# An attention stage in slots of one head, with its copies on ScalarE and GpSimd

### Which function is being tuned?

```python
qkv = (x @ Wqkv + bqkv).reshape(B, L, 3, n_heads, head_dim)
q, k, v = (qkv[:, :, 0], qkv[:, :, 1], qkv[:, :, 2])
scores = jnp.einsum('bqhd,bkhd->bhqk', q, k) / math.sqrt(head_dim)
bias = -jnp.abs(pos[None, :] - pos[:, None]).astype(jnp.float32)
scores = scores + slopes[None, :, None, None] * bias[None, None]
probs = jax.nn.softmax(scores, axis=-1)
out = jnp.einsum('bhqk,bkhd->bqhd', probs, v).reshape(B, L, D)
...
y = jnp.einsum('gtec,egch->gth', combine, expert_out)
```

### Which lines change?

The two query-score units of a block and its four key-score tiles are laid out as four slots. A slot holds one head's key tile and, interleaved with it matmul by matmul, the other head's half of a query unit. Each slot signals ScalarE on its own, and waits for one bank only. Which half of the keys a query unit takes is chosen so that units with a correction at the diagonal meet key tiles with one, and the query unit's ranges come in the other order. The query scores run 10 units ahead instead of 8. The copy of the output goes from VectorE to ScalarE; the sum of the expert rows goes from VectorE (two operations) to GpSimd (four operations), with the gather one pair ahead. The output and its sums are stored together. The table of the corrections is loaded once. The queue issues a pair's maxima and then the load for three pairs ahead, where it loaded four ahead after the pair had ended.

```diff
-LEAD = 8
+LEAD = 10
...
-        tri_k = [m.sb(f"tri_by_key{s}", [P, 2, P], BF16) for s in range(RING)]
+        tri_k = m.sb("tri_by_key", [P, SLOPES, 2, P], BF16)
...
-        part = m.sb("moe_part", [P, D])
+        part = [m.sb(f"moe_part{k}", [P, D]) for k in range(2)]
...
-        STACK_LOADS = 16 * 13
+        STACK_LOADS = 16 * 12
         MAX_LOADS = 16 * 8
-        STORES = 16 * 8
-        TABLES = 16 * (1 + 2 * RING)
+        STORES = 16 * 4
+        TABLES = 16 * (2 + 2 * RING)
...
+            sp.dma_start(tri_k[:].rearrange("p h a q -> p (h a q)"), w["tri_by_key"]).then_inc(tables_loaded, 16)
...
-                sp.dma_start(tri_k[s][:].rearrange("p a q -> p (a q)"),
-                             w["tri_by_key"][bass.ds(slope_of(p), 1)].rearrange("o p q -> (o p) q")).then_inc(stack_loaded[s], 16)
...
-                        sp.dma_start(o_dram[bass.ds(p * 2 * HD + h * HD, HD), cols], osb[s % 2][at:at + HD, :]).then_inc(o_stored[s % 2], 16)
-                        sp.dma_start(s_dram[bass.ds(p * 2 + h, 1), cols], osb[s % 2][at + HD:at + HD + 1, :]).then_inc(o_stored[s % 2], 16)
+                        sp.dma_start(o_dram[bass.ds(p * 2 + h, 1), :, cols].rearrange("o r t -> (o r) t"), osb[s % 2][at:at + HD + 1, :]
+                                     ).then_inc(o_stored[s % 2], 16)
...
-            for p in range(RING):
+            for p in range(RING - 1):
                 load(p, p)
                 if p == 1:
                     maxima(0, 0)
@@ -1531,9 +1530,9 @@
             def body(p, s, turn, more=2):
                 if more:
                     maxima(p + 1, (s + 1) % RING)
-                if not isinstance(p, int):
-                    sp.wait_ge(pv_done, p * QT + QT + 2)
-                    load(p + RING, s)
+                if not isinstance(p, int) or p + RING - 1 < PAIRS:
+                    sp.wait_ge(pv_done, p * QT + 2)
+                    load(p + RING - 1, (s + RING - 1) % RING)
...
             def gather(t, s):
-                pool.wait_ge(rows_used, t + 1)
...
+            def add_expert_rows(t, s):
+                for k in range(2):
+                    pool.wait_ge(gathered[k][s], t // 2 * 16 + 16)
+                    nc.gpsimd.tensor_scalar(part[k][:], rows[k][s][:], route["gate"][:, column(t, k)], None, ALU.mult).then_inc(weighted, 1)
+                pool.wait_ge(weighted, 2 * t + 2)
+                nc.gpsimd.tensor_tensor(part[0][:], part[0][:], part[1][:], ALU.add).then_inc(first_added, 1)
+                pool.wait_ge(first_added, t + 1)
+                nc.gpsimd.tensor_tensor(X[:, bass.ds(t, 1), :].rearrange("p o d -> p (o d)"), X[:, bass.ds(t, 1), :].rearrange("p o d -> p (o d)"),
+                                        part[0][:], ALU.add).then_inc(rows_used, 1)
+                pool.wait_ge(rows_used, t + 1)
+
+            gather(0, 0)
+
             def body(p, s, turn, more=2):
-                gather(p, s % 2)
+                if more:
+                    gather(p + 1, (s + 1) % 2)
+                add_expert_rows(p, s % 2)
                 if more:
                     pool.wait_ge(pv_done, p * QT + 2)
                     stage(p + 1, (s + 1) % 2)
 
-            over_pairs(pool, body)
+            for p in range(PAIRS):
+                body(p, p % RING, p // RING, PAIRS - 1 - p)
...
+        def unit_of(u):
+
+            qb, n = u // 2, u % 2
+            kb = (qb - LEAD // 2) % QT
+            return qb, (qb // 4 + kb // 4 + n) % 2
...
-            return out
+            return out[::-1]
...
-            def first(p, s, u):
-
-                qb, half = u // 2, u % 2
-                pe.wait_ge(s1_read, reusable(p * UNITS + u))
-                for n, (side, a, b) in enumerate(first_ranges(qb, half)):
-                    for h in range(2):
-                        tile = head_rows(h, 0, FIRST_ROWS)
-                        last = T.matmul(ps[:, 2 * half + h, a - half * 512:b - half * 512], qs[s][tile, qb * P:(qb + 1) * P].bitcast(F22),
-                                        ks[s][tile, side, a:b].bitcast(F22), start=n == 0, stop=True, skip_group_check=True)
-                if half == qb // 4:
-                    for part_no in range(2):
-                        for h in range(2):
-                            tile = head_rows(h, 0, ROW_TILE)
-                            after = slice(part_no * ROW_TILE, P)
-                            last = T.matmul(ps[:, 2 * half + h, qb % 4 * P + after.start:qb % 4 * P + P], tri_q[tile, part_no, :],
-                                            tri_k[s][tile, part_no, after], start=False, stop=True, skip_group_check=True)
-                last.then_inc(s1_done, 1)
+            def query_major(p, u, h, step):
+
+                s, (qb, half) = p % RING, unit_of(u)
+                bank = ps[:, 2 * (u % 2) + h, :]
+                ranges, diagonal = first_ranges(qb, half), half == qb // 4
+                if step < len(ranges):
+                    side, a, b = ranges[step]
+                    tile = head_rows(h, 0, FIRST_ROWS)
+                    mm = T.matmul(bank[:, a - half * 512:b - half * 512], qs[s][tile, qb * P:(qb + 1) * P].bitcast(F22),
+                                  ks[s][tile, side, a:b].bitcast(F22), start=step == 0, stop=True, skip_group_check=True)
+                elif diagonal and step >= 2:
+                    tile = head_rows(h, 0, ROW_TILE)
+                    at, after = qb % 4 * P, slice((step - 2) * ROW_TILE, P)
+                    mm = T.matmul(bank[:, at + after.start:at + P], tri_q[tile, step - 2, :], tri_k[tile, slope_of(p), step - 2, after],
+                                  start=False, stop=True, skip_group_check=True)
+                if h == 0 and step == (3 if diagonal else len(ranges) - 1):
+                    mm.then_inc(s1_done, 1)
...
-            def second(p, s, kb, half):
-
-                u = (kb * 2 + half) * 2
-                banks = [SCORE_BANKS[(u + h) % 3] for h in range(2)]
-                pe.wait_ge(exp_ready, score_free(p, u + 1))
-                for n, (side, a, b) in enumerate(second_ranges(kb, half)):
-                    for h in range(2):
-                        tile = head_rows(h)
-                        last = T.matmul(ps[:, banks[h], a - half * 512:b - half * 512], ks[s][tile, side, kb * P:(kb + 1) * P].bitcast(F22),
-                                        qs[s][tile, a:b].bitcast(F22), start=n == 0, stop=True, skip_group_check=True)
-                if half == kb // 4:
-                    for part_no in range(2):
-                        for h in range(2):
-                            tile = head_rows(h, 0, ROW_TILE)
-                            before = slice(0, (part_no + 1) * ROW_TILE)
-                            last = T.matmul(ps[:, banks[h], kb % 4 * P:kb % 4 * P + before.stop], tri_k[s][tile, part_no, :],
-                                            tri_q[tile, part_no, before], start=False, stop=True, skip_group_check=True)
-                last.then_inc(s2_done, 1)
...
+            def key_major(p, u, step):
+
+                s, kb, half, h = p % RING, u // 4, u // 2 % 2, u % 2
+                bank = ps[:, SCORE_BANKS[u % 3], :]
+                ranges, diagonal = second_ranges(kb, half), half == kb // 4
+                if step < len(ranges):
+                    side, a, b = ranges[step]
+                    tile = head_rows(h)
+                    mm = T.matmul(bank[:, a - half * 512:b - half * 512], ks[s][tile, side, kb * P:(kb + 1) * P].bitcast(F22),
+                                  qs[s][tile, a:b].bitcast(F22), start=step == 0, stop=True, skip_group_check=True)
+                elif diagonal and step >= 2:
+                    tile = head_rows(h, 0, ROW_TILE)
+                    at, upto = kb % 4 * P, slice(0, (step - 1) * ROW_TILE)
+                    mm = T.matmul(bank[:, at:at + upto.stop], tri_k[tile, slope_of(p), step - 2, :], tri_q[tile, step - 2, upto],
+                                  start=False, stop=True, skip_group_check=True)
+                if step == (3 if diagonal else len(ranges) - 1):
+                    mm.then_inc(s2_done, 1)
+
+            def first(p, u):
+
+                pe.wait_ge(s1_read, reusable(p * UNITS + u))
+                for step in range(4):
+                    query_major(p, u, 1, step)
+                    query_major(p, u, 0, step)
...
-                second(p, s, kb, 0)
-                for d, u in ahead(kb, more):
-                    if u == 0:
-                        pe.wait_ge(stack_loaded[(p + d) % RING], ((p + d) // RING + 1) * STACK_LOADS)
-                    first(p + d, (p + d) % RING, u)
-                second(p, s, kb, 1)
+                units = ahead(kb, more)
+                for half in range(2):
+                    if units:
+                        d, u = units[half]
+                        if u == 0:
+                            pe.wait_ge(stack_loaded[(p + d) % RING], ((p + d) // RING + 1) * STACK_LOADS)
```

(95 more changed lines are left out.)

### What did one profiled run look like?

The page is one execution under the profiler, slowest core; times in us unless marked ns, Lnnn a source line. Parts: engine busy times, 40 slices in busy tenths (PEclk is TensorE's granted clock), DMA queues, the critical chain, the costliest instruction groups (busy, mean ns, idle before and its releaser), DMA issues. The chain is left out here.

```text
span 1960.6 us, 36442 instructions
## 1 busy us (share of the span) xinstructions
PE 1672.6 (85%) x11472; PEld 1029.0 (52%) x11473; DVE 1168.4 (60%) x1727; ACT 851.1 (43%) x1613; POOL 316.3 (16%) x512
## 2 busy tenths in 40 slices
PE   4697999999996996738799389999999999999946
PEld 3464666666665885613799234444444444444415
DVE  4673222222223775663556279989989899899713
ACT  2321222222223331303444037777777777777730
POOL 1201121211213440010640101111111111111100
PEclk9998999999998997869899669999999999999978
DMA  5440111111112121138353334444444434444126
GB/s 157 154 147 24 43 45 45 45 45 43 48 38 84 56 62 57 60 117 305 121 170 106 77 57 74 81 83 83 78 76 74 73 73 82 84 81 79 21 70 209
DMA packets 108936, 168.04 MB, mean 86 GB/s; under 512 B 22852, under 2 KB 69956, under 8 KB 108460
## 3 DMA queue, kind: packets, MB, share of 16 engines
q1 hardware_dynamic: 98284, 137.87, 27.2%
q0 software_dynamic: 10560, 28.85, 6.4%
HBM read 119.59 MB, written 46.55 MB: 85 GB/s over the span
## 5 line engine op out<-in xcount | busy, mean ns | idle before, releaser
L1698 ACT ACTIVATE prob<-ps_attn 128x512 f32<-128x512 f32 x1024 | 555.9, 595 | 251.4 <-PE ps_attn L1642 182.4
L1724 DVE TENSOR_REDUCE top<-ps_attn 128x2 f32<-128x1024 f32 x512 | 601.1, 1219 | 89.1 <-PE ps_attn L1618 59.8
L1635 PE MATMUL ps_attn<-q_stack,k_stack 54*128 54x512 f32 (+3 forms) x1408 | 260.1, 410 | 43.6 <-ACT prob L1698 12.3
L1635 PEld LDWEIGHTS ps_attn<-q_stack,k_stack 54*128 54x128 f32 x1408 | 118.2, 185 | 312.3 <-ACT prob L1698 268.5
L1655 PE MATMUL ps_attn<-prob,v_stage 128*32 128x512 f32 x2048 | 274.5, 608 | 0.2 <-ACT prob L1698 0.2
L1611 PE MATMUL ps_attn<-k_stack,q_stack 52*128 52x512 f32 (+3 forms) x1408 | 215.8, 383 | 43.4 <-DMA tri_by_key<-in_tri_by_key 32.0
L1293 DVE TENSOR_TENSOR hidden<-silu,ps_routed 128x512 f32<-128x512 f32 x72 | 49.5, 688 | 214.1 <-PE ps_routed L1221 214.1
L1611 PEld LDWEIGHTS ps_attn<-k_stack,q_stack 52*128 52x128 f32 x1408 | 129.4, 193 | 65.7 <-DMA tri_by_key<-in_tri_by_key 32.5
L1221 PE MATMUL ps_routed<-wg,rows_t 128*128 x288 | 137.5, 600 | 1.2 <-ACT rows_t L1260 0.7
L1230 PE MATMUL ps_routed<-wd,hidden_t 128*128 x576 | 136.2, 379 | 1.0 <-DVE hidden_t L1298 1.0
L1221 PE MATMUL ps_routed<-wu,rows_t 128*128 x288 | 135.6, 593 | 0.0
(11 more groups left out here) (282 smaller groups left out, 2494.3 us busy)
## 6 DMA issues: line engine op xcount, KB each, us to landing
k_stack<-k_dram SPq DMA_DIRECT2D x192, 128.0 KB
y_rows_dram<-y_rows SPq DMA_DIRECT2D x72, 128.0 KB, 1.7
xn_rows_dram<-xn_stage SPq DMA_DIRECT2D x64, 128.0 KB, 1.7
wi_raw<-in_wi SPq DMA_DIRECT2D x8, 1024.0 KB, 5.6
wo_raw<-in_wo SPq DMA_DIRECT2D x8, 1024.0 KB
q_dram<-qk_part SPq DMA_DIRECT2D x16, 512.0 KB, 3.6
k_dram<-qk_part SPq DMA_DIRECT2D x16, 512.0 KB, 4.4
q_stack<-q_dram SPq DMA_DIRECT2D x64, 128.0 KB
```

Source lines behind the costliest of these rows:

```text
L1635: last = T.matmul(ps[:, banks[h], a - half * 512:b - half * 512], ks[s][tile, side, kb * P:(kb + 1) * P].bitcast(F22), qs[s][tile, a:b].bi ...
L1698: nc.scalar.activation(prob[kb % 2][:, c, :], ps[:, SCORE_BANKS[u % 3], :], ACT.Exp, scale=UNIT[c % 2]).then_inc(exp_ready, 1)
L1724: V.reduce_max(top[:, half, :, qb], ps[:, 2 * half:2 * half + 2, :], AX.X).then_inc(s1_read, 1)
```

### How long did it take before?

| what | value |
|---|---|
| median of 3 runs (lowest to highest) | 1967.91 us (1966.39 to 1972.24) |
| the profiled execution's own time | 1962.41 us |
| its span | 1960.6 us |
| busy over the span: PE, DVE, ACT, POOL | 1672.6, 1168.4, 851.1, 316.3 us |
| 1300 to 1450 us (attention): PE, DVE, ACT, POOL busy | 142.03, 136.10, 114.15, 16.37 us |
| granted clock in that stretch, DMA share | 1.00, 0.45 |

### Faster or slower?

New time over old: 1.0092, so slower.

The kernel got slower: 1984.65 us, the median of seven runs (1980.03 to 1988.23), where the kernel before took 1966.97 us in seven runs beside it. The ratio is 1.0092, with a 95% interval of 1.0071 to 1.0112; 1904 us had been forecast.

What follows compares the result with a forecast made beforehand. A TensorE-ScalarE ring set the pace; without it the fullest engine, VectorE, binds, with TensorE and ScalarE nearly full. 32 x (22.8 - 20.8) = 64 us less gave 1904 us, between 1880 and 1942 us.

Steps and rivals of the forecast that it cites:

- about 1 us a pair that VectorE loses: Attention: moving the sum of the expert rows off VectorE saves it an estimated 1 us a pair.
- the fullest: Attention: VectorE, with 18.6 us of maxima a pair, binds once the ring doesn't; it needs about 19.5 us.
- the ring of TensorE and ScalarE: Attention: the two engines wait for each other over three banks, 2.80 us a block; slots of one head stop it binding.
- a block takes 2.6 us: Attention: a key block falls from 2.80 us to about 2.6, three nearly full engines not reaching any one's bound.
- The forecast of 20.8 us a pair: Attention: a pair of heads takes 20.8 us after the change, at about 2.6 us a block.
- 22.8 us a pair: Attention: the time of a pair before the change, as used in the sum 32 x (22.8 - 20.8).
- 64 were forecast: Attention, 32 pairs: 32 x (22.8 - 20.8) = 64 us less, the whole predicted gain.
- the new order keeps the loads off the path: Attention's queue: with its new order the loads stay off the path that sets the pace; no separate size given.
- the seam's wait: Between pairs in the attention: a little time beyond 8 x 2.80 = 22.4 us, which the earlier maxima take away.
- Start and end: Outside the attention's pairs: the start and the output projection stay as they are, no change in time.
- The way to a slower kernel that the prediction named: Attention: TensorE waits for VectorE's and ScalarE's banks within one slot; block 2.9 us, kernel 1994 us; chance of slower 0.08.

### Why was the prediction wrong?

**The main cause of the slower time is the sum of the expert rows on GpSimd.** The prediction booked it as about 1 us a pair that VectorE loses, and put at nothing what it costs VectorE that GpSimd works beside it. With the sum alone put back on VectorE, and its gather in the order of before, the changed kernel took 1962.16 us instead of 1984.65, 22.5 us less; with the queue and the stores of before in both kernels, the same step was worth 38.4 us. Two additions of GpSimd fell on the two operations with which VectorE turns the maxima at a pair's end; those took 590 and 569 ns in the mean instead of 175, and 56 of the 62 of them ended within 0.05 us of an addition. That keeps VectorE 0.8 us longer from the scores, once in each pair, on the engine that the prediction itself had named the fullest; 32 x 0.8 is about 26 us, an estimate from these durations, near the 22.6 us by which the 32 pairs shortened (746.5 to 723.9 us). The Trainium skill, in GPSIMD Engine Reference, Specifications, says that GpSimd shares its interfaces to SBUF with VectorE, with contention for VectorE's instructions that run in a two-port performance mode or have two inputs in SBUF. By that rule, the trace agrees: the two operations with two inputs were held up, the reductions out of PSUM took 1220 ns as before.

That the operations were stretched by the meeting is shown: with GpSimd's sum held back until the maxima were turned they took 175 ns again. But that kernel took 1976.54 us, so only 8.1 of the 22.5 us came back. The shift had also moved the gather to where the load starts, and the longest wait for a stack grew from 2.5 to 4.1 us; whether this kept the rest isn't shown, and the meeting's share by itself stays unmeasured.

**The step of the block.** The prediction expected that slots of one head dissolve the ring of TensorE and ScalarE and that a block takes 2.6 us. The mechanism was right in part, and mis-sized: the block went from about 2.80 us to 2.71 to 2.77, a gain of some 0.6 us in eight blocks and not of 2.0 us a pair. Four slots go round between two products with V, on three banks, so the fourth waits for the first one's exponential, and the product of 1.00 us stands behind it: 0.54 + 0.65 + 0.53 + 1.00 = 2.72 us. That this ring sets the block fits the trace, but no run broke it. The forecast of 20.8 us a pair, 8 x 2.6, also left nothing for the pair's seam, where one pair's maxima end and the next pair's stack is wanted (and counted from 22.8 us a pair where its rows gave 22.7). In the changed kernel the two blocks in which VectorE turns the maxima took 3.46 and 3.32 us at the median, together 1.3 us above two others, so that a pair took 23.2 us. With the sum on VectorE the 32 pairs took 723.9 us instead of 740.1, a gain of 16 us where 64 were forecast. With the sum on VectorE and the product moved between the second and the third slot such a ring was left (2.81 us), and the kernel got 31.5 us slower.

**The queue.** The prediction said that the new order keeps the loads off the path and that the earlier maxima take away the seam's wait. TensorE's wait for the maxima did go (28.0 us in 500 before), but the loads came onto the path in its place: TensorE waited for a stack 17 times in 500 us, 30.4 us in all, for up to 2.5 us. Taking that wait away didn't help, since VectorE's delay lies at the same place: with no stack loaded behind the first four the kernel took 2006.33 us, and with the queue's old order and the old stores 1997.69. The new order also gave something that the prediction hadn't counted: with three stacks loaded at the start and not four, the first pair took 24.0 us where it took 28.7. In the kernel before, the new order alone made 1963.55 us of 1966.62, 5.2 us less in the first pair and 2.9 more in the others.

**Start and end.** The prediction left both as they were; they grew by 5.4 and 10.5 us in the profiled executions. At the start, from the first matmul to the first exponential it took 32.0 us instead of 29.0, with two more units made ahead. The wait for tables and the first stack went from 28.6 to 31.5 us, but other kernels that load the same whole table there waited 27.7 to 31.0 us, so it isn't shown that the table makes the difference. At the end, the last store became slow. The changed kernel's timeline, last output copy to first use of the sums:

```profile
1898.78 0.58 ACT L1731 COPY o_stage<-ps_attn 128x512 f32<-128x512 f32 x1 [1.19 <-PE ps_attn L1684]
1907.85 0.65 SPq L1816 DMA_DIRECT2D o_sums<-o_dram  x1
...
1911.04 3.35 DVE L1844 RECIPROCAL o_inverse<-o_sums 128x512 f32<-128x512 f32 x1 [46.64 <-DMA o_sums<-o_dram]
```

The queue went on 8.5 us after the copy's end; before, 4.1 us. The window between, the DMA share being its last column but one, shows why:

```profile
1900.00:1907.00 7.00, 0.00 (x0) 0.00 (x0) 0.00 (x0) 0.00 (x0) 0.00 (x0) 0.79 0.06 20
```

A share of 0.06 is one of 16 DMA engines; the stores of before showed 0.16 (1888 to 1892 us). Joining output and sums made stores of 17 rows. The Trainium skill, in DMA: Bandwidth & Descriptors, "Why a DMA increments its semaphore by 16 and not by 1", says that a DMA is spread over the largest number of engines up to 16 that divides its outermost dimension. By that rule 17 rows go to one engine, and the trace agrees. With the sum on VectorE, the way from the last exponential to the reciprocal took 13.4 us with stores of 17 rows, and 9.1 us with stores of 16 rows and 1 row and the old queue; before the change it took 8.7. The rest of the end, from the reciprocal on, took 71.8 us instead of 66.1 with the output's loads cut in two for each group; that was not isolated, and it spreads: kernels with these cut loads took 69.9 to 74.2 us there, and the kernel before with the new queue alone, where they aren't cut, 68.3.

The way to a slower kernel that the prediction named, waits for both kinds of banks holding a block to 2.9 us, isn't what happened: apart from the two blocks in which VectorE turns the maxima, and the one behind them where the clock fell, blocks got shorter (2.71 to 2.77 us).

### What carries over to other kernels?

Work moved to GpSimd isn't free for VectorE: look at what VectorE does at that moment, and keep GpSimd's operations in SBUF away from VectorE's two-input operations on a path that others wait for. In this kernel moving the sum to GpSimd took 0.96 us a pair from VectorE and gave it 0.8 back where TensorE waits. When a ring is to be loosened with more, smaller slots, count the slots between two long operations against the banks: here four slots on three banks went with a block of 2.72 us, little less than the 2.80 of before. Two waits at one place hide each other: taking the one that the profile names away can leave the time as it is, so undo parts until the time moves.

### What was not expected of the hardware?

A short wait was followed by a slow clock. In the changed kernel with no stack loaded behind the first four, TensorE's weight loads stood 1.8 us until VectorE released them, 0.84 us of it beside the product with V; some 2 us later the granted clock was 0.50 (1410 to 1412 us), and the next block took 4.05 us instead of 2.7, with no stack to wait for. Such a stretch came in 12 of the 30 pairs behind the first, and each made its pair 1.3 us longer; in the changed kernel it came in 4, with the sum back on VectorE in one. Stores of 17 rows ran at 20 GB/s on a single DMA engine for 7 us.
